# One column through gelu behind the last exponents, and one through the exponent's function behind the last gelu, in each step of ScalarE

**Profile.** How to read it: one execution, slowest core, us unless ns; L and a number is a source line. 1 busy time by engine, 2 the same in 40 slices (tenths; PEclk the granted TensorE clock), 3 DMA queues, 4 the chain that set the end, 5 groups by cost and what they waited for, 6 DMA issues and landing times.

```text
span 2316.7 us, 59779 instructions
## 1 busy us (share of the span) xinstructions
PE 2098.8 (91%) x18784; PEld 1694.5 (73%) x18784; DVE 1690.1 (73%) x5146; ACT 1260.6 (54%) x3342; POOL 1220.0 (53%) x1810
## 2 busy tenths in 40 slices
PE   4899899899887599999999999999999999999997
PEld 4688888888876377777777777777777676777775
DVE  3698898898995367676767676767677777777674
ACT  3565565565542255555555555555555555555552
POOL 1555645645645445454545454546565555656552
PEclk9899999999999799999999999999999999999998
DMA  3000000000003200000000000000000000000000
GB/s 101 1 6 6 10 5 6 10 5 6 10 6 127 82 2 1 0 0 0 0 0 0 0 0 0 0 2 11 12 11 9 14 9 14 9 14 9 9 14 10
DMA packets 33478, 30.64 MB, mean 13 GB/s; under 512 B 10382, under 2 KB 32228, under 8 KB 33380
## 3 DMA queue, kind: packets, MB, share of 16 engines
q1 hardware_dynamic: 33380, 29.32, 4.0%
HBM read 20.92 MB, written 8.39 MB: 13 GB/s over the span
## 4 chain that ended last, share of the span: by engine, by line
PE 49%; issue 5%; POOL 5%; ACT 3%; DVE 3%; POOLq 1%; DVEq 0%; ACTq 0%
PE f_H L1300 13%; PE f_H L1312 8%; PE f_F L1181 6%; PE f_F L1182 6%; PE f_O L1243 3%; PE f_O L1257 3%; PE f_T L1229 3%; PE f_F L1191 2%; PE f_S L1216 2%; ACT L1586 2%; PE f_H L1303 1%; PE f_H L1287 1%; POOL f_rstd L1711 1%; ACT f_E L1586 1%; POOL f_kT L1696 1%
## 5 line engine op out<-in xcount | busy, mean ns | idle before, releaser
L1398 DVE CUSTOM_DVE_ANT_0 f_masked<-r_mask,f_S 128x192 f32<-128x192 f32 x512 | 155.1, 351 | 155.9 <-PE f_S L1216 155.9
L1586 ACT ACTIVATE f_E<-f_masked,f_nmax 128x192 f32<-128x192 f32 x512 | 228.2, 448 | 8.3 <-DVE f_nmax L1398 5.9
L1663 POOL TENSOR_TENSOR f_rn<-f_rf,r_nhalf 128x8 f32<-128x8 f32 x128 | 213.8, 1670 | 10.6
L1412 DVE TENSOR_SCALAR f_E<-f_E,f_rsum 128x192 f32<-128x192 f32 x512 | 208.6, 449 | 9.1
L1702 POOL COPY f_V<-f_V 128x512 f32<-128x512 f32 x64 | 39.2, 612 | 302.6 <-PE f_O L1257 302.6
L1669 POOL TENSOR_TENSOR f_rot<-f_rc,f_rs 128x512 f32<-128x512 f32 x128 | 162.8, 1272 | 49.2 <-DVE f_rs L1384 49.2
L1300 PEld LDWEIGHTS f_H<-f_zT,f_w 128*128 128x128 f32 x1280 | 157.9, 196 | 34.1 <-DVE f_zT L1458 17.1
L1419 DVE COPY f_ET<-f_T 128x384 f32<-128x384 f32 x256 | 141.3, 552 | 55.8 <-PE f_T L1229 54.3
L1300 PEld LDWEIGHTS f_H<-f_zT,r_w 128*128 128x128 f32 x1280 | 154.9, 192 | 30.8 <-issue 15.3
L552 DVE SCALAR_TENSOR_TENSOR a_conv<-a_pre,a_cw,a_conv 128x256 f32<-128x256 f32 x288 | 150.5, 580 | 18.7 <-ACT a_prem L700 18.7
L1300 PE MATMUL f_H<-f_zT,f_w 128*128 128x128 f32 x1280 | 160.0, 282 | 3.3 <-DVE r_uT L1468 1.7
(11 more groups left out here) (236 smaller groups left out, 6046.6 us busy)
## 6 DMA issues: line engine op xcount, KB each, us to landing
x_norm<-r_X SPq DMA_DIRECT2D x32, 128.0 KB, 1.7
f_xn<-x_norm SPq DMA_DIRECT2D x32, 128.0 KB, 2.1
out_dram<-f_y SPq DMA_DIRECT2D x32, 128.0 KB, 1.7
r_X<-in_x_dram SPq DMA_DIRECT2D x2, 1792.0 KB, 11.5
r_rope<-in_rope_dram SPq DMA_DIRECT2D x1, 2048.0 KB
r_wqkv<-in_wqkv_dram SPq DMA_DIRECT2D x1, 1536.0 KB
f_wqkv<-in_wqkv_dram SPq DMA_DIRECT2D x1, 1536.0 KB
r_w<-in_w_dram SPq DMA_DIRECT2D x1, 1364.0 KB
```

The costliest lines, as they stand in the source:

```text
L1398: low = dve.tensor_tensor_reduce(masked[g % 2][:, j, :], mask[:, window, j, :], S[j][:, (g % 2) * BAND:(g % 2 + 1) * BAND], 1.0, 3e38, ALU ...
L1412: share = dve.tensor_scalar(E[g % 2][:, j, :], E[g % 2][:, j, :], rsum[:, h:h + 1], None, ALU.mult)
L1586: e = act.activation(E[g % 2][:, j, :], masked[g % 2][:, j, :], ACT.Exp, scale=-1.0, bias=nmax[:, h:h + 1], accum_out=psum_e[:, h:h + 1])
L1663: pool.tensor_tensor(rn[:, part, :], rf[:, part, :], nhalf[:, 0:FH], ALU.pow).then_inc(rn_ready.sem, 1)
```

**Timings so far.**

- time, median of 3: 2318.23 us (2318.22 to 2319.11)
- profiled execution's own time: 2318.55 us
- its span in the profile: 2316.7 us
- TensorE busy: 2098.8 us (91%)
- VectorE busy: 1690.1 us (73%)
- ScalarE busy: 1260.6 us (54%)
- GpSimd busy: 1220.0 us (53%)
- table loads at the exponents (L1586): 62, 79.5 us in all

**Task.**

```
for l in range(2):
    q, k, v = split(shift(x) @ wqkv[l])            # 8 heads of 64
    q, k = rotary(l2norm(q) * qs), rotary(l2norm(k) * ks)
    o = softmax(mask(8 * q @ k.T)) @ v             # windows of 128, and the one before
    x = x + o @ wo[l]
    h = layernorm(shift(x)) @ w1[l] + b1[l]
    a, g = split(h)
    x = x + (a * gelu(g, exact)) @ w2[l] + b2[l]
out = layernorm(x_in + x)
```

**Patch.** ScalarE gets one activation of one column through Gelu behind the fourth group of exponents, and one of one column through Exp behind the last gelu of the step. Both read a constant and write a spare tile that nothing reads.

```diff
+    spare = sb("spare", [P, 2])
...
+        def table_of_gelu(l, w, b):
+            act.activation(spare[:, 0:1], nhalf[:, 0:1], ACT.Gelu)
+
+        def table_of_exp(l, w, b):
+            act.activation(spare[:, 1:2], nhalf[:, 0:1], ACT.Exp)
...
             do(att, exponents, 3)
+            do(att, table_of_gelu)
             do(mlp, gelu, 0)
             do(mlp, gelu, 1)
+            do(mlp, table_of_exp)
             do(frt, qT_out)
             do(frt, v_out)
             do(frt, kT_out)
```

**Forecast.** The prediction took TensorE as the bound, with short waits in each step. About -1.5 us in layer 0 and +8 us in layer 1 gave +6.5 us, or 2324.5 us, range 2311 to 2334 us.

**After the run.** The edit cost 0.71% of the run time.

| | before | changed |
|---|---|---|
| time, median | 2318.67 us (4 runs) | 2335.49 us (4 runs, 2335.47 to 2336.48) |
| ratio, 95% interval | | 1.0071 (1.0058 to 1.0084) |
| profiled execution's own time | 2318.55 us | 2336.48 us |
| its span in the profile | 2316.7 us | 2334.7 us |
| TensorE busy | 2098.8 us | 2101.1 us |

A forecast was written before the change was run, and what follows sets the result against it.

The forecast's parts named there:

- No table load is removed, two are moved: ScalarE, each step: the change removes no table load and moves two of 1.28 us, gelu's and the exponent's.
- In layer 0 the exponent's load is on the chain: Step's start, layer 0: without the load, normalised rows and TensorE follow about 0.3 us earlier a step.
- Nothing is gained in layer 1: Layer 1: the turn of the next rows waits for GpSimd's copy, later than the exponents matter; no gain expected.
- The gelu column moves its load by at most 0.3 us: ScalarE before the gelus: gelu's load moves by at most the 0.3 us it now waits for the hidden layer.
- the cost of the late copy of V: Behind the last gelu, both layers: V's copy ends at about 1019.35, so TensorE's turn of k starts 0.25 us later.
- From the end of the last gelu to the copy of q: ScalarE: last gelu ends 1016.87, load runs to 1018.16, spare column adds 0.1 us, q's copy starts at about 1018.25.
- From the end of V's copy to the turn: TensorE's turn of k, which needs V's bank free: about 0.05 us of signalling after V's copy ends.
- The sum of -1.5 us in layer 0 and +8 us in layer 1: Whole kernel: 31 steps of +0.25 - 0.30 in layer 0, 31 of +0.25 in layer 1; together +6.5 us.
- The strongest way to the other side: V's late copy hidden by more slack at k's turn, layer 0 gaining 0.3 us: about 2309 us; no separate chance given.

**Why the prediction was wrong.**

The prediction was 2324.5 us with a range of 2311 to 2334; measured 2335.49 us. The main cause of the loss is that ScalarE copies V late, which costs 0.50 us in each step. The exponent's table load (1.28 us) and the one-column activation behind it stand ahead of the copy, the copy ends 1.13 us later behind the turn of q (2.85 instead of 1.72 us), and TensorE's turn (transpose) of k, which writes the bank that V is copied out of, waits. With V copied first and the same load and columns behind it the kernel took 2303.5 us instead of 2335.5 us. All eight kernels fit one account, in us from the start of the turn of q:

| | copy of V ends | turn of k starts | time |
|---|---|---|---|
| V's copy ahead of the exponent's load | 0.86 | 2.51 | 2303.5 us |
| load behind V's copy, ahead of k's | 1.72 | 2.51 | 2303.8 us |
| gelu column alone | 1.72 | 2.51 | 2315.5 us |
| before | 1.72 | 2.52 | 2318.6 us |
| changed | 2.85 | 2.99 | 2335.5 us |
| exponent's column alone | 2.85 | 3.00 | 2339.5 us |
| changed, two exponent's columns | 2.94 | 3.09 | 2340.6 us |
| load between q's and V's copy | 3.24 | 3.38 | 2360.3 us |

In the four rows where the copy ends by 1.72 us the turn of k does not move; in the others it starts 0.14 to 0.15 us behind the copy's end. By these figures a copy that ends by about 2.37 us (2.51 - 0.14) would cost nothing; no run has one that ends between 1.72 and 2.85 us. The second row and the kernel before have their turns equally far apart, so what lies between their times, 14.8 us, is put down to the gain of the two moved loads.

- No table load is removed, two are moved: right. Each full step still has two loads of 1.28 us; over the kernel, 128 instead of 125 stand at the exponents, the gelus and the two columns, and no run shows what the three more cost.
- In layer 0 the exponent's load is on the chain, and taking it from the step's start gives about 0.3 us a step: right in kind and a little too low. A pair of neighbouring steps took 46.44 us in layer 0 with the gelu column alone and 45.66 us with the exponent's column as well, behind V's copy and ahead of k's: 0.39 us a step. The Trainium skill, ScalarE: Activation LUTs, Step-by-step: what each stage is for, says that a load for a set that is not active is placed right before its activation. The trace agrees and shows more: in the kernel before, the load at the exponents started only when the row maxima were there, 1.44 us after ScalarE had gone idle, so it stands behind the wait; a column that waits for nothing carries its load ahead of that wait.
- Nothing is gained in layer 1, where the turn of the next rows waits for GpSimd: right for the exponents. The same two kernels took 47.34 and 47.31 us a pair there.
- The gelu column moves its load by at most 0.3 us and stands in the sum with nothing: a small miss. Alone it gave 2315.5 against 2318.6 us. The first gelus start 0.18 us sooner behind the hidden layer's first matmuls (3.17 instead of 3.35 us), and the later group of eight hidden matmuls, which shares its banks with the gelus and with VectorE's gating, takes 1.05 instead of 1.13 us in most steps.
- **The step that failed is the cost of the late copy of V, put at 0.25 us a step.** The mechanism was right and its size wrong, by a factor of two. With the exponent's column as the only change a pair took 46.83 us in layer 0 and 48.47 us in layer 1, against 46.61 and 47.49 us before; that is 0.11 and 0.49 us a step more, net of a gain of 0.39 and 0.02 us at the exponents, so the late copy costs 0.50 us a step in both layers. Of this, the turns of q and k moved apart by 2.99 - 2.52 = 0.47 us, and the down projection starts 0.47 us behind the turn of k (1021.23 to 1021.70) instead of 0.44 us (1019.14 to 1019.58). The cost was what a delay of 1.13 us leaves beyond a slack (0.80 us from the end of V's copy to the turn of k before, of which 0.14 us is needed in any case), so small misses in the terms count in full. From the end of the last gelu to the copy of q I had 1.38 us, measured 1.53 (1018.47 to 1020.00): 0.02 us ahead of the load, 0.02 us behind it, and 0.21 us, not 0.1, from the spare column to the copy. From the end of V's copy to the turn I had 0.05 us, measured 0.14 (1021.09 to 1021.23). Together that is 0.24 us, times 62 steps about 15 us; the last gelu ended 0.02 us sooner behind the turn of q, which leaves the 0.22 us between 0.47 and 0.25.
- The sum of -1.5 us in layer 0 and +8 us in layer 1: both too low. Measured by pairs, it was +0.07 us a step in layer 0 (0.50 lost, 0.39 gained at the exponents, 0.04 by the gelu column) and +0.42 us in layer 1 (0.50 lost, 0.02 and 0.07 gained). For the 13 pairs of each layer that is 13 x 0.14 + 13 x 0.84 = 12.7 us. The steps at the layers' ends gave most of the rest; those near the change of layers, where the exponents' load had not been on the chain, paid up to 0.5 us each and gained nothing (six steps around the layer's change went from 137.6 to 140.0 us).
- The strongest way to the other side, V's copy hidden while layer 0 gains, about 2309 us: did not happen in this order of ScalarE's work, and is what happens with V's copy out of the way: 2303.5 us.

The Trainium skill, ScalarE: Activation LUTs, What ACT_TABLE_LOAD costs, gives 186 ns plus 0.833 ns a column for an activation with immediate scale and bias, and 93 ns of overlap for back-to-back ones. The trace agrees roughly: the spare column took 203 ns, and the next activation started about 0.11 us behind its start where a gelu, a second column, the copy of V or of k followed. The place that mattered did not agree: where the copy of q was the next activation, it started 0.20 to 0.22 us behind the column, unless V had been copied ahead of the load.

**What to carry to other kernels.**

In these kernels a table load stood behind the waits of the activation that needed it; a one-column activation of the same function, put where the engine was idle anyway, carried the load off the critical path (2318.6 to 2303.8 us with both columns). Put it where what follows has the most slack: the idle time in front of the next instruction (0.40 us at q's copy, 1.43 us at k's) says whether 1.5 us fit. Where a copy frees a PSUM bank that TensorE, the bound, writes next, do it ahead of the load (2303.5 us against 2335.5 and 2360.3 us). And when a slack is computed as a difference of large terms, a miss of 0.1 us in each small term, times 62 steps, decides the result.

**What was not expected of the hardware.**

- From a table load's start to the next activation's start it was 1.30 us (1011.64 to 1012.94 before, 2032.82 to 2034.12 with V's copy first), so behind the 1.28 us of the load the switch took about 0.02 us more.
- The copy of q started 0.20 to 0.22 us behind a spare column in three kernels (the changed one, the one with two of the exponent's columns, the one without the gelu column) and 0.11 us behind it when V was copied ahead of the load. Why is open.
- TensorE's turn of k began 0.14 or 0.15 us after the record of V's copy ended, in all four kernels in which it waited, while in the kernel before the turn of yT began 0.06 us after the 128x128 copy that it waited for (1004.07 to 1004.13). This difference is open too.
